# A two-layer convolution block on one NeuronCore: the gate ahead of the filter's products, the last wave's sums in PSUM, and the last power ahead of wave 2's additions

### Which function is being tuned?

```python
def _gn(v, G=32, eps=1e-05):            # v: (2, 64, 64, 64); groups of 2 channels
    g = v.reshape(B_, G, C_ // G, H_, W_)
    ...
    return ((g - m) / jnp.sqrt(s + eps)).reshape(v.shape)

def _L0_conv_ref(p, Wa, ba, Wb, bb, Wg, bg, Wo, bo):
    a = p @ Wa + ba
    b = p @ Wb + bb
    g = jax.nn.sigmoid(p @ Wg + bg)
    ab = jnp.einsum('bijk,bikl->bijl', a, b)
    return g * ab @ Wo + bo

x = x + _L0_conv_ref(_gn(x), ...)
x = x + _L1_conv_ref(_gn(x), filt)      # transposed 4x4 filter per channel, stride 2
```

### Which lines change?

Five things are reordered or placed elsewhere; the values computed are the same.

- **Gate first.** In the even units of waves 2 and 3 ACT runs `gate_out` ahead of both `filter_product`s of image 0; one of these follows it, and one moves into the odd unit. `filter_base1` and both products of image 1 now come at the end of the odd unit. On DVE `z_out` now comes ahead of `filter_right` of image 0, and `filter_right` of image 1 comes after the statistics and z.
- **Last z.** In unit 7 `z_out` is put between the two bn_stats of `x1_part`. On PE `product_o` of the last wave comes ahead of the statistics and the halo.
- **Last sums in PSUM.** The last wave's sum of image 0 is kept in ps_ab (`last_acc`), not in y, and is written to y by the last step only. For wave 2, image 1, DVE's new `filter_right_both` adds both right-hand taps in ps_f and POOL has one addition left, not two; ACT makes one product fewer.
- **Power first.** POOL takes power and coefficients of the last wave before the additions of wave 2. On DVE `deviation` and `variance` of the last job are both ahead of the taps, `variance` just behind `filter_right(2, 0)`.
- **Whole taps.** PE's last products are four whole taps, where before two of them were split so that parts could start before pad and halo. 4 idle products stand before them, before it was 6.

```diff
--- before.py
+++ after.py
@@ -106,6 +106,8 @@
         ps_ot = pb("ps_ot", [128, 2, 512])
         ps_f = pb("ps_f", [128, 512])
         ps_s = pb("ps_s", [128, 512])
+
+        last_acc = ps_ab[:, 1, :].rearrange("p (r d) -> p r d", d=D)
 
         MEANS, SQUARES, COPY = 0, 16, 24
 
@@ -282,11 +284,10 @@
             add_products(1, 1)
             filter_coefs(2)
             filter_base(2)
+            filter_coefs(LAST)
             add_products(2, 0)
             pool.wait_ge(right_ready, 6)
-            link(add_product(2, 1, 0))
-            filter_coefs(LAST)
-            add_product(2, 1, 1).then_inc(add_done, 1)
+            add_product(2, 1, 0).then_inc(add_done, 1)
 
         @block.scalar
         def _(act):
@@ -345,36 +346,33 @@
                 if n == 0:
                     if w >= 2:
                         halo_out(w - 2)
-                        filter_product(w - 2, 0, 0)
-                        filter_product(w - 2, 0, 1)
                     gate_out(g)
                     if w >= 2:
-                        filter_base1(w - 2)
+                        filter_product(w - 2, 0, 0)
                 else:
                     if w >= 2:
-                        filter_product(w - 2, 1, 0)
+                        filter_product(w - 2, 0, 1)
                     if w + 1 < WAVES:
                         transposed_out(w + 1, 0)
                         transposed_out(w + 1, 1)
                     gate_out(g)
                     if w >= 2:
+                        filter_base1(w - 2)
+                        filter_product(w - 2, 1, 0)
                         filter_product(w - 2, 1, 1)
             halo_out(LAST - 1)
             act.wait_ge(x1_ready, 2 * LAST + 1)
-            nc.scalar.activation(y[:, LAST, 0, :, :], x1[:, LAST, 0, 0:ROWS, 0:D], ACT.Copy,
+            nc.scalar.activation(last_acc, x1[:, LAST, 0, 0:ROWS, 0:D], ACT.Copy,
                                  scale=taps[:, LAST, 0:1]).then_inc(last_base, 1)
             filter_product(LAST - 1, 0, 0)
             filter_product(LAST - 1, 0, 1)
+            halo_out(LAST)
             filter_base1(LAST - 1)
+            act.wait_ge(nt_ready, WAVES)
+            act.wait_ge(add_done, 2 * LAST - 2)
+            nc.scalar.activation(prod[:, 1, 1, :, :], x1[:, LAST, 0, 1:ROWS + 1, 0:D], ACT.Identity,
+                                 bias=terms[:, LAST, 0, 4:5], scale=taps[:, LAST, 2:3]).then_inc(last_shift, 1)
             filter_product(LAST - 1, 1, 0)
-            halo_out(LAST)
-            filter_product(LAST - 1, 1, 1)
-
-            act.wait_ge(halo_ready, WAVES)
-            act.wait_ge(nt_ready, WAVES)
-            act.wait_ge(add_done, 2 * LAST - 1)
-            nc.scalar.activation(prod[:, 0, 0, :, :], x1[:, LAST, 0, 1:ROWS + 1, 0:D], ACT.Identity,
-                                 bias=terms[:, LAST, 0, 4:5], scale=taps[:, LAST, 2:3]).then_inc(last_shift, 1)
             act.wait_ge(coef_ready, WAVES)
             nc.scalar.activation(x1b[:], x1[:, LAST, 1, 0:ROWS, 0:D], ACT.Identity,
                                  bias=beta[:, LAST, 1:2]).then_inc(last_base, 1)
@@ -392,11 +390,11 @@
                 dve.wait_ge(xs_in[w][b], 16)
                 return nc.vector.bn_stats(part[:, 0, w, b, :], xs[:, w, b, :, :].rearrange("p r d -> p (r d)"))
 
-            def x1_part(w):
-                dve.wait_ge(x1_ready, 2 * w + 2)
-                for b in range(2):
-                    last = nc.vector.bn_stats(part[:, 1, w, b, :], x1[:, w, b, 0:ROWS, 0:D])
-                link(last)
+            def x1_part(w, b):
+                dve.wait_ge(x1_ready, 2 * w + b + 1)
+                ins = nc.vector.bn_stats(part[:, 1, w, b, :], x1[:, w, b, 0:ROWS, 0:D])
+                if b == 1:
+                    link(ins)
 
             def aggregate(job):
                 for n in range(columns(job)):
@@ -451,11 +449,20 @@
                 nc.vector.scalar_tensor_tensor(y[:, w, b, :, :], x1[:, w, b, 0:ROWS, 1:D + 1], coef[:, w, b, 1:2], base,
                                                ALU.mult, ALU.add).then_inc(right_ready, 1)
 
+            def filter_right_both(w):
+
+                dve.wait_ge(base1_ready, w + 1)
+                dve.wait_ge(halo_ready, w + 1)
+                acc = ps_f[:].rearrange("p (r d) -> p r d", d=D)
+                link(nc.vector.scalar_tensor_tensor(acc, x1[:, w, 1, 0:ROWS, 1:D + 1], coef[:, w, 1, 1:2], acc,
+                                                    ALU.mult, ALU.add))
+                nc.vector.scalar_tensor_tensor(y[:, w, 1, :, :], x1[:, w, 1, 1:ROWS + 1, 1:D + 1], coef[:, w, 1, 3:4], acc,
+                                               ALU.mult, ALU.add).then_inc(right_ready, 1)
+
             def last_tap(k):
                 row, col = k // 2, k % 2
-                yw = y[:, LAST, 0, :, :]
-                link(nc.vector.scalar_tensor_tensor(yw, x1[:, LAST, 0, row:ROWS + row, col:D + col],
-                                                    taps[:, LAST, k:k + 1], yw, ALU.mult, ALU.add))
+                link(nc.vector.scalar_tensor_tensor(last_acc, x1[:, LAST, 0, row:ROWS + row, col:D + col],
+                                                    taps[:, LAST, k:k + 1], last_acc, ALU.mult, ALU.add))
 
             nc.vector.memset(zeros[:], 0.0).then_inc(zeros_set, 1)
             for b in range(2):
@@ -504,38 +511,42 @@
                     b_out(g)
                     x1_out(w - 1, 0)
                     x1_out(w - 1, 1)
+                    z_out(g)
                     if w >= 2:
                         filter_right(w - 2, 0)
-                    z_out(g)
                 else:
                     b_out(g)
+                    x1_part(w - 1, 0)
+                    if w == LAST:
+                        z_out(g)
+                    x1_part(w - 1, 1)
+                    aggregate(X1JOB + w - 1)
+                    if w < LAST:
+                        z_out(g)
                     if w >= 2:
                         filter_right(w - 2, 1)
-                    x1_part(w - 1)
-                    aggregate(X1JOB + w - 1)
-                    z_out(g)
-            deviation(X1JOB + LAST - 1)
             job = X1JOB + LAST
             x1_out(LAST, 0)
+            deviation(job - 1)
+            x1_out(LAST, 1)
             variance(job - 1)
-            x1_out(LAST, 1)
-            x1_part(LAST)
+            x1_part(LAST, 0)
+            x1_part(LAST, 1)
             aggregate(job)
+            deviation(job)
             filter_right(LAST - 1, 0)
-            deviation(job)
+            variance(job)
             dve.wait_ge(last_base, 1)
             dve.wait_ge(pad_ready, WAVES)
             last_tap(1)
-            variance(job)
-            filter_right(LAST - 1, 1)
             dve.wait_ge(halo_ready, WAVES)
             last_tap(3)
+            filter_right_both(LAST - 1)
             dve.wait_ge(last_shift, 1)
-            yw = y[:, LAST, 0, :, :]
-            link(nc.vector.tensor_tensor(yw, yw, prod[:, 0, 0, :, :], ALU.add))
+            link(nc.vector.tensor_tensor(last_acc, last_acc, prod[:, 1, 1, :, :], ALU.add))
             dve.wait_ge(rstd_done, job + 1)
-            nc.vector.scalar_tensor_tensor(yw, yw, rstd[:, 1, LAST, 0:1], x1[:, LAST, 0, 0:ROWS, 0:D], ALU.mult,
-                                           ALU.add).then_inc(y_dve, 1)
+            nc.vector.scalar_tensor_tensor(y[:, LAST, 0, :, :], last_acc, rstd[:, 1, LAST, 0:1], x1[:, LAST, 0, 0:ROWS, 0:D],
+                                           ALU.mult, ALU.add).then_inc(y_dve, 1)
             dve.wait_ge(last_base, 2)
             dve.wait_ge(last_sum, 1)
             nc.vector.scalar_tensor_tensor(y[:, LAST, 1, :, :], ps_ag[:, 0, :].rearrange("p (r d) -> p r d", d=D),
@@ -659,12 +670,10 @@
                 nc.tensor.matmul(below(w), above, x1[:, w, :, 0, 0:D], start=True, stop=False)
                 nc.tensor.matmul(below(w), bottom, mean, start=False, stop=True).then_inc(halo_done, 1)
 
-            def last_product(k, rows, cols):
+            def last_product(k):
                 row, col = k // 2, k % 2
-                return nc.tensor.matmul(
-                    ps_ag[:, 0, :].rearrange("p (r d) -> p r d", d=D)[:, rows, cols], diag[:, k, :],
-                    x1[:, LAST, 1, rows.start + row:rows.stop + row, cols.start + col:cols.stop + col],
-                    start=(k == 0), stop=(k == 2 and rows.stop - rows.start == 1))
+                return nc.tensor.matmul(ps_ag[:, 0, :].rearrange("p (r d) -> p r d", d=D), diag[:, k, :],
+                                        x1[:, LAST, 1, row:ROWS + row, col:D + col], start=(k == 0), stop=(k == 3))
 
             pe.wait_ge(zeros_set, 1)
             idle_products(10)
@@ -704,27 +713,24 @@
                         transposes(w + 1, 1)
                     product_g(g)
                     product_ab(g)
+            idle_products(2, ps_ot[:, 0, :])
+            product_o(LAST)
             stat_product(X1JOB + LAST - 1, 0)
```

(15 more changed lines are left out.)

### What did one profiled run look like?

The page is one execution under the profiler, slowest core; times in us unless marked ns, Lnnn a source line. Parts: engine busy times, 40 slices in busy tenths (PEclk is TensorE's granted clock), DMA queues, the critical chain, the costliest instruction groups (busy, mean ns, idle before and its releaser), DMA issues.

```text
span 66.5 us, 2475 instructions
## 1 busy us (share of the span) xinstructions
PE 47.8 (72%) x1046; PEld 37.2 (56%) x1046; DVE 43.4 (65%) x111; ACT 30.1 (45%) x55; POOL 40.1 (60%) x52
## 2 busy tenths in 40 slices
PE   3999988976979799799099799296499799200000
PEld 3998875745749567488077587253489275100000
DVE  0083499898446859637859937859909958995400
ACT  5300030344841448442989842988034695402100
POOL 1000448099999999408496748496924668199700
PEclk9999999999999999999999999999999999995555
DMA  0799970000000000000001213001221000400074
GB/s 0 262 311 350 357 272 5 0 10 0 0 10 0 10 5 0 0 10 0 0 10 51 107 36 132 0 10 70 92 103 64 0 5 0 158 0 0 0 288 185
DMA packets 2603, 4.84 MB, mean 73 GB/s; under 512 B 288, under 2 KB 416, under 8 KB 2592
## 3 DMA queue, kind: packets, MB, share of 16 engines
q1 hardware_dynamic: 2592, 4.69, 19.7%
HBM read 2.59 MB, written 2.10 MB: 70 GB/s over the span
## 4 chain that ended last, share of the span: by engine, by line
POOL 43%; issue 19%; ACT 8%; PE 7%; DVE 5%; POOLq 1%; ACTq 0%; DVEq 0%
POOL y L248 15%; POOL xb L242 10%; POOL rstd L213 7%; POOL gn L235 7%; ACT prod L337 4%; POOL diag L267 2%; PE ps_ag L594 2%; PE ps_ab L606 2%; PE ps_ot L573 2%; ACT gate L311 2%; ACT rt L298 1%; DVE y L451 1%; DVE gn L471 1%; POOL y L230 1%; DVE rt L476 1%
## 5 line engine op out<-in xcount | busy, mean ns | idle before, releaser
L248 POOL TENSOR_TENSOR y<-y,prod 128x512 f32<-128x512 f32 x12 | 16.2, 1347 | 5.9 <-DVE y L451 5.2
L213 POOL TENSOR_TENSOR rstd<-veps,half 128x2 f32<-128x2 f32 (+1 forms) x7 | 5.6, 804 | 13.6 <-DVE veps L421 13.5
L548 PE MATMUL ps_ab<-zeros 128*128 128x128 f32 x58 | 9.7, 330 | 1.0 <-DVE zeros L460 1.0
L337 ACT ACTIVATE prod<-x,coef 128x512 f32<-128x512 f32 x12 | 8.3, 712 | 4.5 <-POOL coef L225 4.5
L242 POOL TENSOR_TENSOR xb<-xs,par 128x512 f32<-128x512 f32 x8 | 8.6, 1095 | 1.6 <-issue 1.6
L548 PEld LDWEIGHTS ps_ab<-zeros 128*128 128x128 f32 x58 | 8.9, 240 | 1.0 <-DVE zeros L460 1.0
L594 PE MATMUL ps_ag<-rt,par 64*64 64x256 f32 x64 | 5.3, 396 | 4.6 <-ACT gate L311 4.6
L304 ACT ACTIVATE at<-ps_ag,par 128x512 f32<-128x512 f32 x8 | 5.5, 687 | 5.7 <-PE ps_ag L594 5.7
L298 ACT ACTIVATE rt<-ps_ot 128x512 f32<-128x512 f32 x7 | 3.9, 595 | 8.8 <-PE ps_ot L573 8.8
L428 DVE TENSOR_TENSOR bsb<-ps_ab,par 128x512 f32<-128x512 f32 x8 | 5.5, 690 | 2.7 <-PE ps_ab L606 2.7
L311 ACT ACTIVATE gate<-ps_ag,par 128x512 f32<-128x512 f32 x8 | 5.5, 682 | 3.7 <-PE ps_ag L618 3.7
(11 more groups left out here) (57 smaller groups left out, 75.9 us busy)
## 6 DMA issues: line engine op xcount, KB each, us to landing
xs<-x SPq DMA_DIRECT2D x8, 256.0 KB, 4.6
out<-y SPq DMA_DIRECT2D x8, 256.0 KB, 2.1
par<-params SPq DMA_DIRECT2D x1, 353.0 KB, 4.2
par<-params SPq DMA_DIRECT2D x1, 128.0 KB, 3.5
```

The lines of the kernel that those rows point to most:

```text
L213: nc.gpsimd.tensor_tensor(job_of(rstd, job), job_of(veps, job), half[:, 0:columns(job)], ALU.pow).then_inc(rstd_done, 1)
L248: return nc.gpsimd.tensor_tensor(y[:, w, b, :, :], y[:, w, b, :, :], prod[:, n % 2, k, :, :], ALU.add)
L337: nc.scalar.activation(prod[:, n % 2, k, :, :], x1[:, w, b, 1:ROWS + 1, k:D + k], ACT.Copy, scale=coef[:, w, b, k + 2:k + 3]).then_inc(pro ...
L548: nc.tensor.matmul(bank[:, 0:128], zeros[:], zeros[:], start=True, stop=True)
```

### What were the times without the change?

| | us |
|---|---|
| median of 3 runs | 68.67 (68.55 to 69.26) |
| profiled execution, its own time | 68.28 |
| its span | 66.5 |
| PE busy | 47.8 (72%) |
| DVE busy | 43.4 (65%) |
| POOL busy | 40.1 (60%) |
| ACT busy | 30.1 (45%) |

### What was predicted before the run?

POOL was taken to decide the end, with DVE close behind. Its last addition was to move from 62.69 to 57.41, -5.28 us (-1.50 waves, the rest tail), giving 63.4 us from the median 68.67; range 62.5 to 65.5.

### What happened to the run time?

The changed kernel takes 63.3 us (median of 4 runs, 63.02 to 63.55), the kernel before in the same comparison 68.97 (68.55 to 69.45). The ratio is 0.918, 95% interval 0.909 to 0.926. The forecast was 63.4 (62.5 to 65.5). Some executions of each kernel are over 1.5% slower than its fastest one; the ratios in this document are of the others alone, the medians of all.

What follows compares the result with a forecast made beforehand.

Steps and rivals of the forecast that it cites:

- The waves: Forecast term for the reordering up to POOL's power of wave 2: that power starts 1.50 us sooner.
- the tail: Forecast term for the stretch from wave 2's power to POOL's last addition: the rest of the gain, -3.78 us.
- Step 1: Gate ahead, waves 2 and 3: product_b -1.14 in unit 5, -0.70 in unit 6, -1.83 in unit 7.
- Step 2: Last z, unit 7: z starts at 44.27, -2.99; filter_right(1, 1) ends at 46.50, +0.64, with POOL queued behind it.
- Step 3: POOL up to wave 2's base: its own queue decides, not the variance; power starts at 49.27, -1.50.
- Step 4: Power ahead of additions: POOL idles 0.95, additions start at 53.45; buys early coefficients for the last wave.
- Step 5: POOL's tail additions: (2, 0) take 2.62, then only one of 1.27 for (2, 1), ending at 57.41.
- the stretches: DVE operations with two SBUF inputs stretch beside POOL's additions (tap 1.83, sum 1.63); with the sum in PSUM, none expected.
- A: Rival: stretches come from running beside additions, not from operands, so taps and sum stay long; 65.7 us, chance 0.10.
- B: Rival: the waves' gain is lost as moved filter work delays a_out, z or halo; 1.83 later, 65.2 us, chance 0.13.
- C: Rival: PE's clock falls before the last taps, three taking 6.4 and not 3.2; 64.7 us, chance 0.07.
- D: Rival: DVE's in-place summing in PSUM is dear, at 2.7 us an operation; slower than before, 70.4 us, chance 0.02.

Runs made afterwards that it cites:

- a0: The changed kernel run once more with no edit; median 63.62 us, ratio 0.927 to the kernel before.
- e1: Changed kernel with the last wave's sum of image 0 back in y (SBUF), not PSUM; ratio 0.935 to the kernel before.
- e3: Changed kernel with the last z behind both bn_stats and the aggregation again in unit 7; 62.7 us, ratio 0.911 to the kernel before.
- e7: Changed kernel with filter_right(1, 1) moved right behind the last z on DVE in unit 7; median 62.79 us, ratio 0.916 to the kernel before.
- e2: Changed kernel with the old ACT and DVE order: filter products ahead of the gate, filter_right ahead of z and statistics; ratio 0.933 to the kernel before.
- e4: Changed kernel with POOL's last-wave power and coefficients behind both additions of (2, 0) again; ratio 0.924 to the kernel before.
- e9: Kernel before with one edit: the last wave's sum of image 0 kept in PSUM (ps_ab), not y; ratio 0.966 to the kernel before.
- e5: Changed kernel with two POOL additions for (2, 1) again, DVE adding only the right neighbour; ratio 0.946 to the kernel before.
- e9b: The same kernel as e9 run once more; ratio 0.966 to the kernel before.
- e8: e7 with the last stores spread: SP stores (3, 0) ahead of (2, 1), ACT starts the last; median 62.34 us, ratio 0.910 to the kernel before.
- e10: Changed kernel with 2 idle products at PE's start, not 10; median 64.1 us, ratio 0.933 to the kernel before.

### Why was the prediction right, point by point?

The sum was -5.28 and the trace shows 62.69 to 57.34, **-5.35**, of which 0.10 is only that the input came sooner. But two parts of it were wrong and cancel. The waves were put at -1.50 and gave -1.22 (P0 to P2); the tail was put at -3.78 and gave -4.03. That the sum came out within 0.1 is luck in that part; the mechanism is right.

- **Step 1, unit 4 and 5: right.** `product_b` of unit 5 moved by 1.27, with the 0.10 taken off 1.17 (-1.14 forecast), of unit 6 by 0.66, that is 0.56 (-0.70). The 0.48 idle of the halo is the giving back.
- **Step 1, unit 6: mis-sized.** Another -1.13 was added "same pattern as unit 4". It gave 0.92: the shift of `product_b` went from 0.66 to 1.58. z couldn't start at its place, because product ab ended late. The row of before had it, though the prediction took unit 4's for both:

```profile
30.89 0.64 PE L630 MATMUL ps_ab<-at,bsb 64*64 64x64 f32 x32
...
40.83 1.11 PE L630 MATMUL ps_ab<-at,bsb 64*64 64x64 f32 x32
```

  The same 32 passes took 0.47 longer in unit 6. Before, the gate came later still and hid it. It goes with the waves' gain: -1.22 in the first trace, -0.94 in a0 with the long pause, -1.45 in e1, whose waves are unedited and whose product ab took 0.89, not 1.14.
- **Step 2: the rows right, the worth wrong.** z came at 44.59 (44.27 forecast), `filter_right(1, 1)` ended at 46.80 (46.50). That it is late next, with POOL behind it, was in the prediction and decides: e3 shows the last z's move costing about 0.4 where the gate is early, since it pushes `filter_right(1, 1)` back, and e7 shows 0.8 to be had by moving that alone. The prediction named the price and never compared it with what z's 2.99 bought.
- **Step 3: the mechanism right, the attribution too large.** POOL's own queue starts the power, at 49.45 (49.27). The whole of -1.50 was booked to the waves; by e2 the new order in them is worth 0.4 to 0.9, according to the pause. The rest, 0.57 from before to e2, goes with the last z and with `product_o` ahead of the statistics and the halo; no run tried either by itself on the old order.
- **Step 4: right.** The idle is 0.94 (0.95), additions at 53.49 (53.45). e4: it buys nothing here.
- **Step 5 and the stretches: right, and the largest part.** By e9 the sum in PSUM alone gives 2.30; by e5 the dropped addition 1.34. Together 3.64 of the 4.03. The other 0.39 is of the rest of the new order in the tail; the runs don't split it further. Taken out of the changed kernel, the sum in PSUM is worth only 1.01 (e1): there both taps lie beside the power, not beside an addition. DVE wrote PSUM at 0.76 a tap and 0.69 for the sum, against the 0.75 taken.
- **The end**: last addition 57.34 (57.41), DVE 57.67 (57.5), PE's taps 55.28 (55.6).
- **Rivals.** A falls by e1 and e9b. B was the right doubt at a wrong size: of the waves' gain 0.28 is missing, not 1.83. C's clock fell in one trace and cost 0.16. D: no DVE operation on PSUM was over 0.8.

### What carries over to other kernels?

Where one engine feeds another's queue, follow what the first does last, not only what it does first: moving the last z ahead of the second bn_stats and the aggregation brought it forward by 0.44 us and made the end 0.38 us later, because an operation behind it was what POOL waited for. When a wait is removed, look for what the waiting had hidden, in the same row of each repetition, not of one. And an accumulator that VectorE updates in place beside GpSimd's additions is best kept in PSUM: here that alone was 2.3 us in the old order and 1.0 in the new one.

### What did the runs show of the hardware that was not expected?

**Who pays for a collision differs.** In the earlier trace rows DVE's first tap, started 0.01 us ahead of an addition by the profile, took 1.83 and the addition wasn't longer. In e1 the taps kept 0.75 each and POOL's power took 1.25, not 0.70; then the sum took 1.70. The Trainium skill (SBUF — State Buffer, "SBUF: two separate sides") says that whichever starts first has the port pair for the whole instruction and the other blocks. e1 and e9b agree on what collides (a DVE operation with two SBUF inputs does, one with an input in PSUM doesn't); the tap of the earlier trace rows fits "first" only if the profile's starts are off by a little, since the addition follows another without a gap.

**A pause at a fixed place of PE's instructions.** The 32 passes of product ab of unit 6 take 0.64 us where nothing holds them (e9b). They took 0.83 to 0.89 in e1, e2 and e9, 1.11 before, 1.14 in the first trace of the changed kernel, and 1.41 in a0. Where the profile splits the row (changed, a0, e3 to e8) the pause is always behind the 21st pass, 0.16 to 0.19 us in five traces and 0.44 to 0.47 in three, with "issue" as its releaser. With 16 passes fewer ahead of it, it moved on by 16 (e10). The starts of the single matmuls put it behind PE's 847th matmul in every trace that has it: in those, in before, e1, e2 and e9, where the row isn't split, and in e10. In e9b the 848th followed without a pause. It goes with P0 to P2 at 19.73 against 20.01. That it has to do with the loading of instructions is a guess. Each trace records eight transfers of instructions, 16 KB each, on a queue of their own, and one ended ahead of the pause, but the pause ended 1.35 us after that in the first trace, 1.57 in a0 and 1.95 in e10, so it isn't simply the wait for that transfer. No run shows more.

**PE's clock can fall in a gap that the change closes.** The busy time by stretch of e9, which has the waves of before:

```profile
46.00:48.00 2.00, 0.65 (x33) 0.52 (x28) 1.97 (x6) 1.08 (x2) 1.51 (x2) 0.97 0.35 131
48.00:50.00 2.00, 2.00 (x10) 2.00 (x10) 0.85 (x5) 0.45 (x3) 1.03 (x1) 0.50 0.05 20
```

PE was busy 0.65 of 2 us, then its clock was at 0.50 (1.2 GHz). Counted from P0, x1 of the last wave came 1.6 us later than in before. e9b shows the same (0.62 and 0.53 in 48 to 52), and once more ahead of it: 0.71 and 0.50 in 34 to 38, after PE had stood still for 1.65 us in front of `product_a` of unit 5, a wait that the change cuts to 0.44. In the trace of before the clock held at 1.00 there, with the same 0.65. In the changed kernel PE is busy 1.65 in that stretch, and in none of its traces or its variants' did the clock fall there. That the fuller stretch is the cause is likely but wasn't tried by itself. The clock held in this stretch in both traces from which the -5.35 is read, so it is no part of that.

**e10's price.** Without the eight idle products PE stood still from 2.25 to 5.4 us, then the 14 idle passes ahead of the first transposes took 3.33 instead of 1.81 and the transposes 1.54 instead of 1.30, and P0 came at 31.98, not 29.72. That execution took 65.0; the median is 64.1, 0.5 to 0.8 above the changed kernel's two medians, where at most 0.5 was expected.
